# One stripe of masked attention: scores moved between VectorE and ScalarE

### Which function is being tuned?

```python
scores = (Wh @ a1)[:, None] + (We @ a2)[None, :]
e = jnp.where(scores > 0, scores, ALPHA * scores)      # leaky relu
e = jnp.where(adj > 0, e, NEG_BIG)                     # 8192 x 8192 mask
attention = jax.nn.softmax(e, axis=1)
h_prime = attention @ entity_embs + item_embs
x = layernorm(x + elu(h_prime))
```

### What was edited?

In the last stripe of the first layer every fourth tile went by ScalarE's relu and three of four by VectorE's maximum. Now the line for this stripe is gone, the rule for the later half of a first-layer stripe leaves it out, and all its tiles fall to the last rule of the function: three of eight by VectorE (u % 8 of 2, 5, 7), five of eight by ScalarE. In numbers, 48 scores by VectorE and 16 by ScalarE become 24 and 40.

```diff
             return True
         if L == LAYERS - 1 and s == NS - 1:
             return u < 2
-        if L == 0 and s == NS - 1:
-            return u % 4 == 0
-        if L == 0 and u >= TS // 2:
+        if L == 0 and s < NS - 1 and u >= TS // 2:
             return u % 2 == 0
         if L > 0 and s == 0 and SB <= u < 5 * SB:
             return u % 4 != 2
         ...
         return u % 8 not in (2, 5, 7)
```

### What did one profiled run look like?

One profiled execution on the slowest core, in us unless ns is written; L12 is line 12 of the kernel. 1 busy time (PEld: TensorE's weight loads), 2 busy tenths in 40 slices (PEclk: granted clock), 3 DMA queues, 4 the chain that ended last, 5 costly groups with the idle time before them and its releaser, 6 DMA issues.

```text
span 3493.0 us, 86458 instructions
## 1 busy us (share of the span) xinstructions
PE 3272.3 (94%) x36772; PEld 1453.8 (42%) x36772; DVE 3118.4 (89%) x4924; ACT 2969.7 (85%) x2990; POOL 410.1 (12%) x414
## 2 busy tenths in 40 slices
PE   3899999999999898999999999899999999998998
PEld 2333333333333333444444443334444444444776
DVE  6989898898987999999999997999999999978887
ACT  1898778787887668999999999898999999987876
POOL 2001010010110431000000002510000000000233
PEclk8899999999999999999999999999999999999999
DMA  9998787787873111112112221111222222223763
GB/s 146 134 206 127 116 122 119 111 121 115 123 116 98 50 62 62 69 68 77 71 72 74 74 74 71 63 63 62 74 74 74 74 74 74 74 74 110 262 256 97
DMA packets 118083, 347.46 MB, mean 99 GB/s; under 512 B 15296, under 2 KB 84928, under 8 KB 84928
## 3 DMA queue, kind: packets, MB, share of 16 engines
q0 software_dynamic: 67584, 67.12, 21.0%
q1 hardware_dynamic: 45984, 270.62, 20.9%
q10 hardware_dynamic: 4128, 4.19, 0.6%
HBM read 474.02 MB, written 69.21 MB: 156 GB/s over the span
## 4 chain that ended last, share of the span: by engine, by line
PE 41%; issue 21%; ACT 19%; DVE 16%; POOL 2%; SPq 0%; DMA 0%; DVEq 0%; ACTq 0%; POOLq 0%
PE banks L1234 15%; ACT prob L633 14%; PE banks L1221 9%; DVE scrap L796 7%; PE banks L1242 5%; PE banks L1329 5%; ACT banks L622 4%; DVE banks L876 4%; PE banks L1209 3%; POOL e_small L529 1%; ACT rows L545 1%; PE banks L1155 1%; PE banks L1196 1%; DVE adj_f L1033 0%; PE banks L1117 0%
## 5 line engine op out<-in xcount | busy, mean ns | idle before, releaser
L796 DVE CUSTOM_DVE_ANT_0 scrap<-t_row,ring 128x1024 int8<-128x1024 f32 x1536 | 1824.0, 1226 | 12.1 <-ACT t_row L637 3.9
L1234 PE MATMUL banks<-prob,h_mem 128*64 128x512 f32 x6144 | 1625.8, 609 | 48.3 <-ACT prob L633 26.3
L633 ACT ACTIVATE prob<-banks,at_col 128x1024 f32<-128x1024 f32 x912 | 1014.2, 1112 | 156.5 <-PE banks L1221 151.2
L1221 PEld LDWEIGHTS banks<-big_diag,ring 128*64 128x64 fp8e4 x24576 | 762.8, 110 | 714.6 <-issue 446.3
L1221 PE MATMUL banks<-big_diag,ring 128*64 128x128 bf16 x24576 | 974.6, 222 | 73.3 <-DVE banks L876 72.7
L876 DVE SCALAR_TENSOR_TENSOR banks<-rows,nb_col 128x1024 f32<-128x1024 f32 x624 | 806.7, 1297 | 263.6 <-ACT prob L633 207.1
L622 ACT ACTIVATE banks<-rows,tb_col 128x1024 f32<-128x1024 f32 x912 | 1019.5, 1118 | 9.7
L633 ACT ACTIVATE prob<-banks,t_col 128x1024 f32<-128x1024 f32 x624 | 692.1, 1109 | 87.4 <-PE banks L1221 87.0
L1209 PEld LDWEIGHTS banks<-rows_sb,sel 3*128 3x128 bf16 x1824 | 85.5, 91 | 748.0 <-ACT banks L622 518.8
L1234 PEld LDWEIGHTS banks<-prob,h_mem 128*64 128x64 f32 x6144 | 308.0, 136 | 186.0 <-ACT prob L633 128.3
L1209 PE MATMUL banks<-rows_sb,sel 3*128 3x512 bf16 x1824 | 355.1, 386 | 5.3 <-ACT banks L622 4.2
(11 more groups left out here) (176 smaller groups left out, 986.2 us busy)
## 6 DMA issues: line engine op xcount, KB each, us to landing
ring<-mask_bytes SPq DMA_DIRECT2D x192, 1024.0 KB, 4.8
ring<-in_adj POOLq DMA_DIRECT2D x128, 512.0 KB, 12.4
mask_bytes<-ring SPq DMA_DIRECT2D x64, 1024.0 KB, 4.6
out_x<-x_cur SPq DMA_DIRECT2D x8, 256.0 KB, 3.7
prob<-in_L_gnn_a SPq DMA_DIRECT2D x6, 0.2 KB, 6.7
prob<-in_L_gnn_W SPq DMA_DIRECT2D x3, 16.0 KB, 6.6
h_mem<-in_L_gnn_entity_embs ACTq DMA_DIRECT2D x1, 0.2 KB, 13.4
x_cur<-in_x ACTq DMA_DIRECT2D x1, 0.2 KB, 24.8
```

What stands on the lines that cost most here:

```text
L633: act.activation(prob[:, k % PROBS, :], z(k), ACT.Exp, bias=shift[:, lp, jb:jb + 1]).then_inc(exp_done, 1)
L796: dve.tensor_tensor_reduce(scrap[:, no % 2, :], t_row[:, W * c:W * c + W], chunk(g)[:, b, :], 1.0, -3.0e38, ALU.subtract, ALU.max, part_ma ...
L1221: last = pe.matmul(into[F * i:F * i + F, P * b:P * b + P], edges8(g)[:, b, at:at + F], big_diag[:, :], start=False, stop=False, skip_group ...
L1234: last = pe.matmul(banks[F * h:F * h + F, 6, :], x_aug[:, jb, :], prob[:, k % PROBS, BANK * h:BANK * h + BANK], start=fresh, stop=False, s ...
```

### What were the times without the change?

| | |
|---|---|
| median of 3 runs | 3495.17 us (3494.76 to 3496.1) |
| the profiled execution's own time | 3494.83 us |
| its span in the trace | 3493.0 us |
| TensorE (PE) busy | 3272.3 us, 94% of the span |
| VectorE (DVE) busy | 3118.4 us, 89% |
| ScalarE (ACT) busy | 2969.7 us, 85% |
| GpSimd (POOL) busy | 410.1 us, 12% |
| mean granted TensorE clock | 0.988 |

### What was expected?

TensorE was to bound the changed stripe: 144.9 + 1.6 + 8.2 = 154.7 us, or 148.3 + 9.3 = 157.6 us; taken as 158 us, a gain of 8.4 us. Forecast 3486.8 us, range 3482 to 3494 us.

### Did it help?

Change in run time: -0.31%.

| | before | after |
|---|---|---|
| median | 3495.65 us (7 runs, 3494.76 to 3496.67) | 3485.64 us (7 runs, 3481.2 to 3486.07) |
| span of the profiled execution | 3493.0 us | 3483.8 us |
| changed stripe (first layer, last stripe) in the trace | 166.5 us | 157.8 us |
| the next 118 us, to the copy of accumulators in the stripe behind it | 117.9 us | 116.5 us |

The kernel is faster by 0.31%: the ratio is 0.9969 with a 95% interval of 0.9958 to 0.9981. The stripes are measured from one copy of the accumulators to the next (of `acc_t`, in the trace the second of a pair of copies, to `e_x`): 1122.8 to 1289.3 us before, 1123.5 to 1281.3 us after. Of the 9.2 us by which the spans differ, 8.7 us lie in the changed stripe and 1.4 us in the 118 us behind it; ahead of the stripe the kernel after had lost 0.7 us and in the rest another 0.1 us, where nothing was changed.

The account below looks back on a forecast made before the run.

Parts of the forecast that it names:

- VectorE as the bound before: Last stripe of the first layer: VectorE sets the pace, busy 131 of 139 us from 1150 us on, TensorE only 122.
- A rival: Changed stripe: the number of VectorE-scored tiles counts; with shortened maxima it stays above 162 us; no chance given.
- What moves: Changed stripe, 24 scores turned over: VectorE loses 32 us, ScalarE gains 27 us, TensorE 9.3 us from 48 selector matmuls.
- TensorE as the bound after: Changed stripe: TensorE becomes the bound and the stripe takes 158 us, a gain of 8.4 us.
- 154.7 us by the stripe before it: Changed stripe: 144.9 us, plus 1.6 us for four more ScalarE scores, plus 8.2 us for the next layer's row fills.
- The second sum: Changed stripe: TensorE's 148.3 us busy now plus 9.3 us is 157.6 us.
- The step that was off: Changed stripe: some of the 21 us ScalarE's row copies wait for TensorE reach the exponentials, so 158 us taken.
- The feared case: Changed stripe: ScalarE's 136 + 21 us hold TensorE in nearly every tile; 170 us, time about 3499 us; slower given 0.08.
- Given back later: After the changed stripe: nothing of the 8.4 us gain is given back, since layer 2 keeps its shares.

### Why was the prediction right?

**The main cause.** In the last stripe of the first layer VectorE's load set the pace, and the change took 24 scores (the leaky relu of a tile) of 1.3 us from it. The stripe went from 166.5 to 157.8 us, 8.7 of the 9.2 us by which the span fell. Two runs of the kernel before show it: with 24 of VectorE's row maxima there shortened to 64 columns (24 us less for VectorE, and nothing for another engine to take over) the stripe fell by 13.3 us and the time to 3481.25 us; with TensorE's product of probabilities and features halved instead, the stripe stayed (167.7 us) and so did the time (3493.94 us against 3494.58 us).

**VectorE as the bound before.** The prediction read this from VectorE's busy time (131 of 139 us) and from TensorE's waits for its scores, and it holds. A rival was that a tile scored by VectorE is slow in itself, through the line of exponential, score, mask and next exponential. It falls as the main cause with the run that shortened the row maxima: the 48 scores stayed, and the stripe fell to 153.1 us.

**What moves.** Predicted: VectorE minus 32 us, ScalarE plus 27, TensorE plus 9.3. Measured over the stripe: VectorE's busy time from 149 to 120 us (minus 29, since two of its 48 scores before ran just ahead of the stripe's start), ScalarE's from 110 to 134 (plus 24), TensorE's selector matmuls, two for each tile that ScalarE makes, from 6.6 to 15.5 us (plus 8.9). The price of a ScalarE score for TensorE was taken from the busy time of 72 selector matmuls in the stripe before, where TensorE is saturated (14.0 us, 0.19 us each), not from the mean duration of one (384 ns). These matmuls overlap, so the mean would have said 48 x 0.384 = 18 us, about all of TensorE's idle time in the stripe (166.4 minus 148.3 us), and no gain at all.

**TensorE as the bound after, and the size.** The forecast stripe was 158 us, from 154.7 us by the stripe before it and 157.6 us by TensorE's own busy time (148.3 plus 9.3); it took 157.8 us. With 24 row maxima of VectorE shortened in the changed kernel as well the stripe lost only 1.3 us more, and with TensorE's product halved there it lost 7.0 us. TensorE is the bound, but by a small margin: 27 us less work for it gave 7.0 us. Whether ScalarE's relief would give something too was not measured. What the handed-over work costs shows beside the kernel before with the shortened maxima: 24 us less for VectorE and nothing more for TensorE gave 153.1 us, 29 us less for VectorE and 8.9 us of selector matmuls more for TensorE gave 157.8 us.

That the size came out within 0.2 us is in part luck. The second sum let TensorE's busy time grow by 9.3 us and left it no idle time. Measured, its busy time grew by 4.9 us, from 148.5 to 153.4 us, and it stood idle for 4.4 us; the two errors cancel. Of the 8.9 us of the selector matmuls 1.4 us were made up by the product and the sums of the denominators, which got shorter by that (68.1 to 67.6 us and 35.0 to 34.1 us); the rest, 2.7 us by these groups, lies in more overlap with other matmuls, which the busy time of a group by itself does not show.

On this the Trainium skill, page "Perfetto Trace Analysis", section "Identifying the Most-Contended Engine", says that the share of matmul busy time is no good measure of how close TensorE is to its peak, and that MFU (the share of the peak arithmetic rate) and the busy share of its weight loads are to be used instead. Here the weight loads are busy for 56.3 of 157.8 us of the changed stripe (36%), against ScalarE's 85% and VectorE's 76%, so by this share, with MFU not worked out, TensorE would come last of the three; the run with the halved product shows that it set the stripe. The matmul busy share, 97%, pointed to it, but it did not tell by how much TensorE leads: 27 us less work for it gave 7.0 us.

**The step that was off.** The prediction expected some of the waits of ScalarE's copies of the next layer's row, which wait for TensorE, to reach the exponentials, and took 158 us for the stripe in place of the sums' 154.7 and 157.6 us. These waits fell instead, from 21.0 to 10.3 us, and those of the exponentials for TensorE's masks from 26.9 to 8.7 us. ScalarE's extra work went into its own idle time, which shrank from 57 to 24 us of the stripe. Its waits were only in part VectorE's late scores, handed on by TensorE: with VectorE's row maxima shortened in the kernel before, the copies still waited 17.1 us and the exponentials 20.1 us. What took the rest of them away no run shows by itself. The feared case, ScalarE's longer queue holding TensorE up in nearly every tile (170 us for the stripe), did not come: the matmuls of the product waited 2.6 us for exponentials, 2.5 us before, and although the selector's weight loads waited 11.9 us for ScalarE's relus (2.6 before), TensorE as a whole stood idle for only 4.4 us.

**Given back later.** Nothing was, as predicted. The 118 us behind the stripe were even 1.4 us shorter, but this is no work that the change saved: the granted TensorE clock in the first 10 us there was 0.83 before and 1.00 after, and eight matmuls in that place took 3.37 us before and 1.89 us after. The changed kernel with VectorE relieved further had the dip again (0.83, and 117.8 us for the stretch), so the 1.4 us do not come with the change for sure.

### What carries over to other kernels?

When work can be made on either of two engines, balance it by the stage, not by the kernel: here VectorE had 89% of the span and TensorE 94%, and in most of this one stripe their roles were reversed (131 and 122 of 139 us). Take the price of the handed-over work as busy time over many instructions, since a mean duration of overlapping instructions counts the same time twice; here it was 0.19 us for a selector matmul in the saturated stripe (72 in 14.0 us) and in the unsaturated one (34 in 6.6 us) alike. It is an upper bound where the work also overlaps with other groups: 8.9 us of it raised TensorE's busy time by 4.9 us. A wait of a third engine (here ScalarE's copies) need not grow when that engine gets more work: ScalarE got 24 us more, and its copies' waits halved.

### What did the runs show of the hardware?

The granted clock fell within otherwise dense work. In the stripe before the change it stood at 1.00, until TensorE, busy for only 2.78 of 5 us with one gap of 1.99 us before a late score, was granted 0.66 in the next 5 us, a mean of its two levels, 1.2 and 2.4 GHz (from 1200 to 1203 us it was 0.50, the lower one):

```profile
1195.00:1200.00 5.00, 2.78 (x46) 1.50 (x48) 5.00 (x9) 1.38 (x2) 0.00 (x0) 1.00 0.00 0
1200.00:1205.00 5.00, 5.00 (x36) 1.13 (x34) 4.57 (x7) 4.26 (x5) 0.00 (x0) 0.66 0.07 13
```

There four matmuls of the product took 1.63 us in place of 1.03, and the eight of the denominators behind them 1.94 in place of 1.06. After the change no such dip is left in the stripe; whether these 1.5 us are among the 8.7 us gained was not tested. At the start of the next stripe TensorE waits 0.4 us (1.1 us with its product halved) and then 1.4 us in every one of the kernels; in five of the six traces the granted clock had a mean of 0.83 there over 10 us, in that of the changed kernel it stayed at 1.00. In the changed kernel with VectorE relieved, which did dip, TensorE had been busy for all of the 10 us before it, as it had been in the changed kernel, which did not; what tells the two apart was not found. The Trainium skill, page "TensorE: Matmul & The Clock Gate", section "What's actually happening", says that the point at which the clock changes at the start of a kernel varies from run to run. No run here shows that for one kernel, as each left one trace; these two traces, of two kernels with the same waits there, leave it open.
